# The last step of a fused attention, MLP and graph kernel written as its own program, tile by tile

## The edit

A function `last(b)` on each engine takes the place of `step(None, None, B - 1)`. In it the MLP's second layer, the values, the features and the output go tile by tile, in banks of their own; the padding matmuls are two groups of four. In the step ahead of it (`h is None`) the transposes and the output product of attention go tile by tile; graph difference and scores 3 come behind the second norm's moments and its power; graph values 3 come behind part of the first layer of the MLP; ScalarE writes the high part of the normed rows itself and converts the edges of batch 7 there.

```diff
+++ sync: last(b)
+                for t in range(NT):
+                    sp.wait_ge(y_done, NT * b + t + 1)
+                    sp.dma_start(out_view[b][:, t], acc[:, t]).then_inc(y_out, 16)
+++ gpsimd: step
-                graph_difference(3)
+                if h is not None:
+                    graph_difference(3)
...
                     nc.gpsimd.tensor_tensor(rstd2[:], rstd2[:], minus_half[:], ALU.pow).then_inc(rstd2_done, 1)
...
+                if h is None:
+                    graph_difference(3)
+                if a is not None and h is None:
+                    pool.wait_ge(ln2, 5 * (a + 1))
+                    nc.gpsimd.tensor_tensor(x1[:], x1[:], row[:, R_B2:R_B2 + 1, :]...
+++ gpsimd: last(b)
+                pool.wait_ge(addb_step, 4 * b + 1)
+                pool.wait_ge(y_done, NT * b)
+                nc.gpsimd.tensor_tensor(adj_f..., edge[:, 0:NL]..., ALU.mult).then_inc(adjw_done, 1)
...
+                for t in range(NT):
+                    pool.wait_ge(fin_sf, t + 1)
+                    nc.gpsimd.tensor_tensor(acc[:, t], sf[:, t], bout, ALU.add).then_inc(fin_acc, 1)
...
+                for t in range(NT):
+                    pool.wait_ge(o2_done, U * b + t + 1)
+                    pool.wait_ge(fin_acc, t + 1)
+                    nc.gpsimd.tensor_tensor(acc[:, t], acc[:, t], o2[:, t], ALU.add).then_inc(fin_acc, 1)
+++ scalar: step
+                if h is None:
+                    act.wait_ge(wo_psum, a)
+                    for t in range(NT):
+                        act.wait_ge(fin_attnT, t + 1)
+                        nc.scalar.activation(token_tile(attnT[0], t), tile_bank(bk[2 + t]),
+                                             ACT.Copy).then_inc(fin_attnT_hi, 1)
...
+                if h is None:
+                    graph_weights(0)
+                    graph_exp(2)
+                    edges_in(b + 1)
+                    graph_weights(1)
+                    graph_exp(3)
+                    graph_weights(2)
+                    act.wait_ge(x2T_psum, a + 1)
+                    for dst, done in ((nT2[0], nT2_hi), (nT2_f32, nT2_done)):
+                        for k in range(ND):
+                            nc.scalar.activation(dst[:, k], bk[2][:, k * L:(k + 1) * L], ACT.Identity, ...
+                    graph_weights(3)
+++ vector: step
+                if h is None:
+                    for t in range(NT):
+                        dve.wait_ge(fin_attnT_hi, t + 1)
+                        nc.vector.tensor_tensor(token_tile(attnT[1], t), tile_bank(bk[2 + t]),
+                                                token_tile(attnT[0], t), ALU.subtract).then_inc(fin_attnT_lo, 1)
+                if b is not None:
                     graph_scores(2)
...
+                if h is None:
+                    dve.wait_ge(xres_done, a + 1)
+                    for t in range(NT):
+                        dve.wait_ge(fin_wo, t + 1)
+                        nc.vector.tensor_tensor(x1[:, t], bk[t][:, 0:D], x1[:, t], ALU.add).then_inc(fin_x1, 1)
...
+                    moments(a, mv2, stats2, rstd2, ln2)
+                    graph_scores(3)
+++ vector: last(b)
+                high(0)
+                high(1)
+                low(0)
+                low(1)
+                high(2)
+                low(2)
+                high(3)
+                low(3)
+                rows_out(b - 1)
...
+                value_rows(0)
+                value_sum(0)
...
+                nonzero(0)
+                dve.wait_ge(adjw_done, b + 1)
+                nc.vector.tensor_reduce(vb[:], adj_f, AX_X, ALU.add).then_inc(addb_step, 1)
+                value_low(0)
+                value_rows(1)
...
+                features(0)
+                value_sum(1)
+                value_low(1)
+                nonzero(1)
+                features(1)
+                dve.wait_ge(fin_sfT_hi, ND)
+                for k in range(ND):
+                    nc.vector.tensor_scalar(kvT[:, k], FIN_SFT[0][:, k * P:k * P + KROW],
+                                            col[:, C_BSELF + k:C_BSELF + k + 1], None, ALU.add).then_inc(kv_done, 1)
+                features_low(0)
+                features_low(1)
...
+                graph_scores(0)
+                dve.wait_ge(vp_psum, b + 1)
+                nc.vector.tensor_tensor(VB..., ALU.mult).then_inc(vb_done, 1)
+                graph_scores(1)
+                graph_scores(2)
+                graph_scores(3)
+                for u in range(U):
+                    graph_out(u)
+                    if u >= NT:
+                        rows_finished(u - NT)
+++ tensor: step
+                if h is None:
+                    graph_scores(1)
+                    pe.wait_ge(attn_done, NT * a + 1)
+                    transpose_tile(bk[2], attn, 0).then_inc(fin_attnT, 1)
+                    graph_scores(2)
+                    pe.wait_ge(attn_done, NT * (a + 1))
+                    transpose_tile(bk[3], attn, 1).then_inc(fin_attnT, 1)
+                    graph_scores(3)
+                    for t in range(NT):
+                        pe.wait_ge(fin_attnT_hi, t + 1)
+                        output_product(t, range(2))
+                    graph_transpose(0)
+                    for t in range(NT):
+                        pe.wait_ge(fin_attnT_lo, t + 1)
+                        output_product(t, (2,)).then_inc(fin_wo, 1)
+                    graph_transpose(1)
+                    graph_values(0)
+                    graph_transpose(2)
+                    graph_values(1)
+                    for t in range(NT):
+                        pe.wait_ge(ln2, 5 * a + 4 + t)
...
+                    last.then_inc(x2T_psum, 1)
+                    graph_transpose(3)
+                    graph_values(2)
+++ tensor: last(b)
+                for k in range(ND):
+                    pe.wait_ge(nT2_hi, ND * b + k + 1)
+                    for m in (0, 2, 4):
+                        for n in (0, 1):
+                            mm(FIN_H[m // 2]..., w1[PASSES[n][0]]..., nT2[0][:, k, 0:L], ...)
+                pe.wait_ge(nT2_lo, b + 1)
+                first_layer(0, (2,))
+                first_layer(1, everything)
+                graph_values(3, b - 1, bk[G_BK[3]])
+                first_layer(2, (2,))
...
+                first_layer(7, everything)
+                pe.wait_ge(o2_done, U * (b - 1) + 1)
+                second_layer(0, 0, 3 * NM).then_inc(fin_mlp, 1)
+                pe.wait_ge(o2_done, U * (b - 1) + 2)
+                second_layer(1, 0, 15)
+                pe.wait_ge(o2_done, U * b)
+                pe.wait_ge(fin_v, 1)
+                transpose_tile(FIN_VT[0], v, 0).then_inc(fin_vT, 1)
+                second_layer(1, 15, 3 * NM).then_inc(fin_mlp, 1)
+                pe.wait_ge(fin_vT_lo, 1)
+                token_product(bk[0], vT, self_v, 0).then_inc(fin_self, 1)
+                pe.wait_ge(fin_v, 2)
+                transpose_tile(FIN_VT[1], v, 1).then_inc(fin_vT, 1)
+                pe.wait_ge(fin_sf, 1)
+                transpose_tile(FIN_SFT[0], sf, 0).then_inc(fin_sfT, 1)
+                pe.wait_ge(fin_vT_hi, 2)
+                token_product(bk[1], vT, self_v, 1, range(2))
+                pe.wait_ge(fin_vT_lo, 2)
+                token_product(bk[1], vT, self_v, 1, (2,)).then_inc(fin_self, 1)
+                keep_warm(4, bk[2])
+                pe.wait_ge(fin_sf, 2)
+                transpose_tile(FIN_SFT[1], sf, 1).then_inc(fin_sfT, 1)
+                pe.wait_ge(kv_done, ND * (b + 1))
...
+                pe.wait_ge(fin_sfT_hi, 2 * ND)
+                graph_queries(0, 0, range(2))
+                pe.wait_ge(fin_sfT_lo, 2 * ND)
+                graph_queries(0, 0, (2,))
+                pe.wait_ge(khr_done, b + 1)
+                nc.tensor.transpose(bk[5][:, P:2 * P], khr[:], ident).then_inc(khT_psum, 1)
+                graph_queries(0, 1)
+                graph_queries(1, 0)
+                pe.wait_ge(kb_done, ND2 * ND * (b + 1))
+                graph_scores(0, ND2 * ND * b + 1)
+                graph_scores(1, ND2 * ND * b + 1)
+                graph_queries(1, 1)
+                keep_warm(4, bk[5])
+                graph_scores(2, ND2 * ND * b + ND + 1)
+                graph_transpose(0)
+                graph_scores(3, ND2 * ND * b + ND + 1)
+                graph_transpose(1)
+                pe.wait_ge(vb_done, b + 1)
+                graph_values(0, b, bk[0])
+                graph_transpose(2)
+                graph_values(1, b, bk[1])
+                graph_transpose(3)
+                graph_values(2, b, bk[2])
+                graph_values(3, b, bk[3])
```

More of the change, by code:

```diff
@@ L204, in build, with max_heads, max_slot @@
         S_BK, ST_BK, MAX_BK = bk[0:2], bk[2:4], (bk[7], bk[6], bk[6])
+        def max_heads(b, g):
+            return (12, 16) if b is None and g == 2 else MAX_HEADS[g]
+        def max_slot(b, g):
+            return 1 if b is None and g == 2 else g % 2
+        values_bank = bk[7]
```

(154 more changed lines are left out.)

228 lines of the change are left out of this document (193 added, 35 removed).

## The computation

```python
def block(x, cond):                        # per batch, 16 heads of 16
    n = adaln(x, cond, w_adaln1, b_adaln1)
    q, k, v = n @ wq.T + bq, n @ wk.T + bk, n @ wv.T + bv
    attn = softmax(where(mask, -inf, q @ k.T / 4)) @ v
    x = x + attn @ wo.T + bo
    n = adaln(x, cond, w_adaln2, b_adaln2)
    return x + gelu(n @ w1.T + b1) @ w2.T + b2          # 256 -> 1024 -> 256

def graph(v, q, adj):                      # adj [8, 256, 256, 11], int32
    q_exp = where(v.sum(-1) == 0, 0, q)
    self_feat = concat([v, q_exp]) @ W_self.T + b_self
    output = self_feat
    for d in range(2):                     # only the first 20 neighbours
        A = (adj if d == 0 else swapaxes(adj, 1, 2))[:, :, :20]
        kv = self_feat[:, :20]
        aff = where(A.sum(-1) > 0, heads(self_feat @ Wq[d].T + bq[d])
                    @ heads(kv @ Wk[d].T + bk[d]).T / 4, -9e15) + A @ w_bias + b_bias
        output += einsum(softmax(aff) @ kv, Wout[d]) + bout[d]
    return v + relu(output)
```

## Baseline

| | us |
|---|---|
| median of 3 runs | 447.48 (447.33 to 447.92) |
| the profiled execution | 447.29 |
| its span | 445.5 |

### One profiled run, no edit

One profiled execution on the slowest core, in us unless ns is written; L12 is line 12 of the kernel. 1 busy time (PEld: TensorE's weight loads), 2 busy tenths in 40 slices (PEclk: granted clock), 3 DMA queues, 4 the chain that ended last, 5 costly groups with the idle time before them and its releaser, 6 DMA issues.

```text
span 445.5 us, 10530 instructions
## 1 busy us (share of the span) xinstructions
PE 418.2 (94%) x3715; PEld 373.2 (84%) x3715; DVE 347.2 (78%) x775; ACT 244.8 (55%) x480; POOL 172.1 (39%) x182
## 2 busy tenths in 40 slices
PE   7869999999999999999999999999999989989995
PEld 7767799889897988789887988789887989679884
DVE  1688369868997799868996799868986899868474
ACT  6345664656646574555647473655647472647223
POOL 6820345043704254133704254233704252324424
PEclk9969999999999999999999999999999999999999
DMA  7790520052002600152003600142002500010000
GB/s 270 250 318 10 167 72 2 22 152 75 24 4 63 181 27 1 29 142 72 24 1 82 162 24 1 46 125 72 24 1 83 137 25 2 26 54 25 0 2 24
DMA packets 19977, 31.46 MB, mean 71 GB/s; under 512 B 2272, under 2 KB 12272, under 8 KB 19696
## 3 DMA queue, kind: packets, MB, share of 16 engines
q1 hardware_dynamic: 19664, 30.60, 23.9%
q10 hardware_dynamic: 288, 0.52, 0.4%
HBM read 16.16 MB, written 2.11 MB: 41 GB/s over the span
## 4 chain that ended last, share of the span: by engine, by line
issue 38%; PE 28%; POOL 17%; DVE 11%; ACT 3%; DMA 2%; POOLq 1%; SPq 0%; ACTq 0%; DVEq 0%
PE bk L1098 6%; POOL hT_lo_part L459 4%; POOL s L499 3%; PE bk L1225 3%; PE bk L1123 3%; PE bk L1186 3%; PE bk L1256 2%; PE bk L1157 2%; PE bk L1107 2%; PE bk L1127 2%; POOL x L468 1%; DVE mx L815 1%; POOL x L492 1%; DMA KS<-mask_scratch 1%; DVE nT_hi L1062 1%
## 5 line engine op out<-in xcount | busy, mean ns | idle before, releaser
L815 DVE TENSOR_REDUCE mx<-bk 128x2 f32<-128x512 f32 x128 | 84.1, 683 | 7.1 <-PE bk L1157 6.7
L1157 PE MATMUL bk<-KS,QS 126*128 126x256 f32 x256 | 54.3, 300 | 6.4 <-DVE mx L815 4.3
L479 POOL TENSOR_TENSOR adj_i<-adj_i,edge 128x880 f32<-128x880 f32 x8 | 15.3, 1918 | 99.9 <-DVE cnt L841 99.9
L1186 PE MATMUL bk<-QS,KS 128*128 128x256 f32 x256 | 53.7, 302 | 0.2
L663 ACT ACTIVATE cw_f<-bk 128x512 f32<-128x512 f32 x64 | 36.3, 596 | 29.0 <-PE bk L1186 28.1
L1157 PEld LDWEIGHTS bk<-KS,QS 126*128 126x128 f32 x256 | 39.9, 196 | 10.7 <-DVE mx L815 7.8
L499 POOL TENSOR_TENSOR s<-s,mx 128x320 f32<-128x320 f32 x32 | 23.4, 730 | 60.7 <-DVE mx L971 60.7
L1186 PEld LDWEIGHTS bk<-QS,KS 128*128 128x128 f32 x256 | 37.7, 189 | 9.6 <-issue 5.9
L663 ACT ACTIVATE PT_late<-bk 128x512 f32<-128x512 f32 x64 | 36.3, 596 | 6.9 <-PE bk L1186 6.1
L459 POOL TENSOR_TENSOR hT_lo_part<-hT_lo_part_f,cw 128x512 fp32r<-128x512 f32 x24 | 32.0, 1335 | 17.0 <-DVE cw L866 16.8
L553 ACT ACTIVATE hT_lo_part_f<-bk,col 128x256 f32<-128x256 f32 x64 | 26.8, 472 | 15.8 <-PE bk L1098 15.1
(11 more groups left out here) (173 smaller groups left out, 1127.7 us busy)
## 6 DMA issues: line engine op xcount, KB each, us to landing
QS<-qp SPq DMA_DIRECT2D x23, 256.0 KB, 4.1
KS<-kp SPq DMA_DIRECT2D x23, 256.0 KB, 3.7
adj_i<-in_adj SPq DMA_DIRECT2D x8, 440.0 KB, 3.4
xt<-in_x SPq DMA_DIRECT2D x8, 256.0 KB, 3.2
x<-in_x SPq DMA_DIRECT2D x8, 256.0 KB, 2.7
out<-acc SPq DMA_DIRECT2D x8, 256.0 KB, 2.2
ow_lo_f<-in_ow_w SPq DMA_DIRECT2D x1, 1280.0 KB, 10.3
gw<-in_gat_w SPq DMA_DIRECT2D x1, 1024.0 KB, 6.8
```

Source lines behind the costliest of these rows:

```text
L815: nc.vector.tensor_reduce(mx[:, t, n:n + 2], S_BK[j % 2][:].rearrange("p (h q) -> p h q", h=2), AX_X, ALU.max).then_inc(max_done, 1)
L1157: last = mm(S_BK[j % 2][:, i * L:(i + 1) * L], QS[0:SCORE_K, n + i, t * P:(t + 1) * P], KS[0:SCORE_K, n + i, :], start=True, stop=True)
L1186: last = mm(ST_BK[n % 2][:, t * L:(t + 1) * L], KS[:, n, t * P:(t + 1) * P], QS[:, n, :], start=True, stop=True)
```

## Expected

The prediction took the serial end (last batch's MLP and graph part, and the step before) as bound by its chain of waits, not engine throughput. 447.5 - 2.7 - 5.0 = 439.8 us, range 437.0 to 443.0.

## Timing with the edit

New time over old: 0.9871, so faster.

| | before | after |
|---|---|---|
| median, us (range, runs) | 447.40 (446.98 to 447.92, 4) | 441.68 (441.01 to 442.23, 4) |
| ratio, 95% interval | | 0.9871 (0.9852 to 0.989) |
| the profiled execution, us | 447.29 | 442.23 |
| its span, us | 445.5 | 440.4 |

The change makes the kernel 5.7 us faster. These lines of the page after are the busy tenths of four engines and the granted clock in 40 slices. A slice is 11.0 us long here against 11.1 us before, so the digits of the loop are shifted a little; the last four slices are the changed part.

The account below looks back on a forecast made before the run.

Parts of the forecast that it names:

- From the MLP to the first scores: Path from the MLP to the first graph scores: 12.66 us before, 7.7 us forecast for the new path, about 5.0 us less.
- only tile 0 gates the keys: Between MLP and first scores: keys wait for tile 0 alone, its values transposed inside tile 1's second layer; no separate size.
- The padding: Last step's padding matmuls, cut from 41 to 8: they mostly filled waits, such as the 1.55 us of thirteen matmuls.
- The counter-case: Graph part: less padding lowers the granted clock, roughly 12 us of real matmuls double, about 452 us; chance of slower 0.04.
- Into the MLP: Output projection, value matmuls and edge conversion together: 2.7 us less by the end of the second layer.
- the output projection: Twelve matmuls behind a whole-tile low part: tile by tile, 1.1 us come earlier, the low part itself about 0.2 us.
- the value matmuls: Sixteen matmuls before the first layer, 1.74 us: half go behind its start, half move ahead; 1.0 us counted.
- the edge conversion on ScalarE: ScalarE's chain in the MLP: the 0.83 us conversion leaves; 0.4 us of it counted as VectorE waits on nothing there.
- The power ahead of the last graph difference: Step ahead of the last: moving the power itself gains nothing, as GpSimd was free.
- The tail: First scores to last row, 11.04 us before: near 1 us gained and 1 us given back, so no net change.
- Two GpSimd additions: End of the tail: two fewer additions on GpSimd gain near 1 us.
- the later query group: Tail: second-direction queries between scores, together with VectorE's value-row write, give 1 us back.

## Looking back

### Why the prediction was right, and where it was not

The forecast was faster, 439.8 us with a range of 437.0 to 443.0; measured were 441.68 us. The direction and the main cause were right; the gain was forecast as 7.7 us and was 5.7 us.

**The main cause** is the last step's own program. With the new last step alone, and the step ahead of it as before, the stretch from the last heads' first reciprocal to the end of the span was 46.55 us, where the kernel before took 50.74 and the changed kernel takes 45.32: 4.19 of 5.42 us. Inside it the largest part is the way from the end of the MLP's second layer to kv, the rows from which the keys are made: 7.24 us before, 4.92 with the new last step alone, 3.95 with both. With the two tiles of values and features run together again the changed kernel lost 1.50 us. The rest of the gain on that way was not isolated by a run; the two traces show half-size hand-overs (0.44 us for a value addition on VectorE that took 0.70). From kv to the first scores it takes 1.00 us less, and with the second query group put ahead of these scores again they came 0.51 us later.

**From the MLP to the first scores** I forecast 5.0 us less, as one estimate for the whole path. It was 4.29 us less (12.66 before, 8.37 after). The step behind it was that only tile 0 gates the keys. In the queues as they are written tile 1 gates them too. ScalarE's and VectorE's timelines of the changed kernel:

```profile
420.76 0.63 ACT L822 ACTIVATE sfT_hi<-bk,col 128x128 fp32r<-128x128 f32 x2 [0.52 <-PE bk L1394]
```

```profile
421.96 0.41 DVE L1323 TENSOR_SCALAR kvT<-bk,col 128x32 f32<-128x32 f32 x2
```

ScalarE was done with tile 0's features at 421.39 us, and kv was written from 421.96 us on, 0.57 us later, as tile 1's features stand ahead of it in VectorE's queue; TensorE, too, transposes tile 1's features ahead of the keys. The counts and sums of the edges (0.74 and 0.98 us on VectorE's part of the chain) cost little here: they lie beside tile 1's second layer, which ended at 418.42 us, and tile 0's product started at 418.62 us. These two delays are read from the trace; no run changed them.

**The padding.** That it mostly filled waits was right, and more so than I thought. With all 41 padding matmuls out of the kernel before, the stretch was 50.62 against 50.74 us, and the timed ratio 1.0023 (1.0002 to 1.0045). The counter-case, that the granted clock falls without padding and the time goes to 452 us, did not come: in that kernel's trace the clock stayed at 1.00 in a window in which TensorE was busy for 3.82 of 7.60 us, and in the changed kernel's it was 1.00 from 380 to 435 us. The slowest of the ten runs without padding (450.55 us) had a mean clock of 0.978 over the whole run, and no trace shows in which part it was lower; that stays open.

**Into the MLP: the step that failed.** I forecast 2.7 us less by the end of the second layer, all of it from the step ahead: 1.3 us from the output projection, 1.0 us from the value matmuls and 0.4 us from the edge conversion on ScalarE. It was 1.07 us less, and little of it came from there: with the step ahead as before and the last step new, the second layer ended 23.56 us behind the reciprocal, against 24.41 before and 23.34 with both. So the step ahead gave 0.22 us of the 2.7, and the last step the other 0.85.

The projection's 1.3 us came: VectorE's addition behind it starts 4.23 us behind the reciprocal, 5.50 before, so 1.27 us less. With the fourth graph scores put back ahead of that addition it starts at 4.68 us, so 0.45 of the 1.27 us come from their new place, and 0.82 from the projection.

The 1.0 us of the sixteen value matmuls (graph part of batch 6) did not come, and most of the projection's gain was lost with it. Half of them were to move ahead of the norm, half behind the start of the first layer. None moved ahead: eight still stand on the chain between the norm and the first layer (0.94 us), and eight moved into the first layer, which TensorE runs through nearly without a break, so their 0.84 us came back there. The first layer started 1.56 us earlier (9.97 us behind the reciprocal, 11.53 before), and its last matmul ended only some 0.4 us earlier; the other 0.3 us lost inside it were not isolated.

The edge conversion of 0.83 us was worth nothing where I put its 0.4 us: from the end of the first layer the second took 6.51 us with the conversion still between the gelus, and 6.49 without it, as VectorE itself held it, with two low parts in a row (1.20 us) ahead of the third high part. With one of them moved into VectorE's idle time the first tile ended at 20.13 us instead of 20.37. Its worth is further behind: as the edges are converted in the step ahead, VectorE can count them there too, and kv comes 0.97 us sooner (3.95 us behind the second layer, 4.92 with the step ahead as before). The two traces show it in TensorE's wait for the low part of tile 0's values, 0.21 against 1.18 us. The forecast did not have that.

What did shorten the second layer (7.14 us before) stands in the last step. The chain of the kernel before, and GpSimd's timeline:

```profile
411.85 1.52 DVE cw L866
```

```profile
411.78 1.28 POOL L459 TENSOR_TENSOR hT_lo_part<-hT_lo_part_f,cw 128x512 fp32r<-128x512 f32 x1 [0.36 <-DVE cw L866]
```

Before, GpSimd made three of the four low parts of the hidden rows, and VectorE's rounding beside one of them took 1.52 us, with TensorE waiting 0.75 us behind it. In the changed kernel VectorE makes all four, and that rounding takes 0.42 us. That this rounding held the layer is read from the trace; no run changed it alone.

**The power ahead of the last graph difference** gains nothing, as forecast, and the reason is more than GpSimd being free. With the old order the end of the span was 45.25 us behind the reciprocal against 45.32. The new order hides the fourth graph scores in VectorE's wait for the power, but the difference then runs on GpSimd beside the second normalisation of VectorE, and that takes twice its time. VectorE's timeline of the changed kernel, and then GpSimd's:

```profile
402.10 1.15 DVE L886 TENSOR_SCALAR attn<-x,mv,rstd 128x256 f32<-128x256 f32 x2
...
416.37 0.83 DVE L1308 TENSOR_SCALAR cnt<-cnt 128x80 f32<-128x80 f32 x1
```

```profile
402.25 0.85 POOL L513 TENSOR_TENSOR s<-s,mx 128x320 f32<-128x320 f32 x1 [0.25 <-DVE mx L1094]
...
415.22 1.91 POOL L555 TENSOR_TENSOR adj_i<-adj_i,edge 128x880 f32<-128x880 f32 x1 [4.80 <-DVE acc L893]
```

The second normalisation took 0.83 us where it takes 0.42 alone, and the count 0.83 where it took 0.20 before. The normalisations end at 403.25 us, 0.15 us behind GpSimd's difference (403.10); the count ends at 417.20, 0.07 us behind GpSimd's weighting of the edges (417.13). The Trainium skill, "SBUF — State Buffer", "Who interferes with whom", says that a VectorE operation in a two-port mode, which a tensor_scalar can enter, and a GpSimd one exclude each other for a whole instruction. The trace agrees: the work of VectorE ends just behind that of GpSimd, whatever its own size.

**The tail.** I forecast 11.04 us as before; it was 11.47 us up to the last row. Two GpSimd additions left the end, as forecast. But the value-row write of VectorE now stands between the first and the second scores for 0.68 us, the rows of each tile are finished one behind the other on VectorE (435.76 to 438.26 us), and the later query group leaves gaps at the scores. Its place is still right: with it ahead of the first scores the last row was finished 0.52 us later. Unforeseen were 0.49 us behind the last row. The output leaves in two transfers of 128 KB, and the median from issue to landing is 1.7 us where that of the one of 256 KB was 2.2 us.

The misses add up, and three of the four point the same way: 1.6 us too much into the MLP, 0.7 us too much behind it, 0.4 us too little charge at the tail, less 0.5 us of the transfer, is 2.2 us. That brings 7.7 to 5.5 us, against 5.42 in the traces and 5.7 in the timed runs. The time fell inside the range because that was wide enough for them.

### What to carry to other kernels

Where a serial end works in whole batches of two tiles, let the first tile's chain start inside the second tile's matmuls; look first for the operand that needs one tile only (here kv), and see that nothing of the other tile stands ahead of it in its engine's queue. Work that is taken off the chain and put into a stretch in which the same engine runs without a break has not left it: count it there. Work taken from one engine's chain can pay on another engine, by what it lets that one do earlier (here the counting of the edges). The padding matmuls on this chain of waits were a wait with another name; ask what releases the work behind them.

### What the runs showed of the hardware

Nothing ahead of the last two steps was edited in any run, yet the last heads' first reciprocal came between 392.78 and 396.26 us. The difference arises at the start. The busy time by window between 22 and 34 us of four kernels (the kernel before, the changed one, the changed one with the two tiles of values and features run together, and the one with the second query group ahead of the first scores; the columns are the us of the window, PE, PEld, DVE, ACT and POOL busy with counts, granted clock, DMA share and GB/s):

```profile
22.00:34.00 12.00, 8.38 (x43) 7.42 (x44) 9.77 (x18) 5.92 (x8) 2.67 (x4) 0.72 0.93 301
```

```profile
22.00:34.00 12.00, 8.66 (x43) 7.58 (x41) 9.96 (x18) 6.09 (x8) 2.67 (x4) 0.72 0.96 309
```

```profile
22.00:34.00 12.00, 9.92 (x53) 7.86 (x54) 10.87 (x17) 5.63 (x9) 2.76 (x5) 0.86 0.87 288
```

```profile
22.00:34.00 12.00, 8.31 (x38) 7.57 (x38) 8.00 (x11) 3.82 (x7) 3.07 (x5) 0.57 0.93 295
```

The granted clock of TensorE there was 0.72, 0.72, 0.86 and 0.57, a mean of its two levels, and the reciprocal came at 394.76, 395.08, 392.78 and 396.26 us: the lower the clock at the start, the later the rest. In the other four traces it was 0.72 and the reciprocal came between 394.25 and 394.85 us. From 60 to 390 us the clock was 1.00 in all eight. A difference of 1 us at the end of this kernel can thus be read from a trace only against a point close to it.
